# A six-layer attention network on one core: VectorE's last rotary product ahead of the refining steps, and two buffers for the rounded weight pieces, made in steps 6 to 11 of a layer

## Chip, core and metric

The program runs on one core of a Trainium2 chip. The metric is device time in microseconds. The median of three runs of the kernel before is 2939.37 us (2938.77 to 2940.89).

## What is computed

A cross-attention layer with exponential gates comes first (the "opening" below); it takes about 5% of the time and is not touched. Then six layers run on 64 sequences of 64 tokens with 128 features each. Per layer, in the reference's words:

```python
qkv = shift_tokens(x) @ Wqkv                      # 128 -> 3 * 1024
q, k, v = split(qkv)                              # 16 heads of 64
q = l2norm(q) * qs;  k = l2norm(k) * ksc          # rows of length one
q = q*cos*scale + rotate_half(q)*sin*scale        # rotary, with a growing scale
k = k*cos/scale + rotate_half(k)*sin/scale
out = local_attention(q, k, v) @ Wo               # window of 32, softmax over 64
x = out + x
h = layernorm(shift_tokens(x)) @ W1 + b1          # 128 -> 2 * 341
x = (a * gelu(gate)) @ W2 + b2 + x
```

All of it is float32.

## The kernel before

**Tiling.** Two sequences, 128 tokens, are a tile; two tiles are a pair. A layer has 16 pairs, the program 96. The work of a pair is spread over several steps: in step k TensorE projects pair k to q, k and v, transposes and attends pair k-1, makes the output product of pair k-2 (L854), and runs the feed-forward part of pairs k-3 and k-4. Each engine has its own function `step(k, q, L)` with its order written out by hand; q is the step's number in the layer, and steps run on over layer boundaries. Engines meet by semaphores alone, and each waits in its own order.

**Rounded weights.** The projection is made of three products in a rounded format: rounded tokens by rounded weights (w_hi), by the rest of the weights (w_lo), and the rest of the tokens by w_hi. Each layer's weights are so split into w_hi and w_lo, in six pieces of 512 columns. For the next layer this is done while the present one runs, from w_raw, one piece a step, in steps FIRST_CUT to FIRST_CUT + 5 (4 to 9). ScalarE casts a piece of w_raw to w_cut (`cut_hi_at`, L1124), as the third thing of its step, ahead of the exponent of the softmax (`exponent`, L1175). GpSimd subtracts w_cut from w_raw (`cut_lo_at`, L516), late in its step, between a sum of rotary parts (L489) and the second softmax scaling (`normalise`, L507). SyncE writes both to w_parts in DRAM (`put_parts`, L353 and L355). There is one w_cut, so ScalarE waits before a cast until the piece before has been put and subtracted:

```python
if i > 0 or later(L):
    act.wait_ge(hi_put, 96 * L + 16 * i)
    act.wait_ge(lo_cut, 6 * L + i)
nc.scalar.copy(w_cut[:], w_raw[:, sl]).then_inc(hi_cut, 1)
```

SyncE's queue runs in order: for each layer it puts the twelve parts, loads the raw weights of the layer after the next, fetches w_hi and w_lo when the last pair of the layer has been projected (`get_parts`), and then loads wo, w1 and w2 (`next_layer`), each behind the last use of the old ones; the w2 load (L376) stands behind the layer's last down product, which TensorE makes in step 3 of the following layer. Only then come the puts of the following layer.

**Norm and rotary part.** For each of eight chunks of q and k of a pair (two tiles a, four chunks u) ScalarE squares the chunk, VectorE sums the squares (L1502) and multiplies the chunk by the cosine and sine tables (`rotary`, L1515, from the accumulator bank to the arena), and GpSimd adds the two products (`rotary_sum`, L489). When all eight sums of a pair are there, VectorE refines an inverse square root in nine small steps on 128 x 64 numbers (`newton_ops`, L1547 to L1566) and GpSimd scales the eight chunks with the result, rinv (`scale_qk`, L498). TensorE then transposes them (L793); the first of these transposes also needs the bank that the last rotary product reads. VectorE's step ends like this:

```python
sum_squares(k, 1, 2)
rotary(k, 1, 2)
sum_squares(k, 1, 3)
newton_ops(k)
rotary(k, 1, 3)
ffn_hidden(k - 3, 0)
```

At the start of a layer VectorE also makes the layer's rotary tables (`new_tables_at`, L1653) before the first rotary product of the step. Other lines that are spoken of: L576 and L841, the products with v; L1184, the evacuation of the transposed probabilities.

Of the kernel before, what the change touches and what calls it, by code (L numbers as in the profile page):

```python
# [7 lines left out]
F32 = mybir.dt.float32  # L8
# [12 lines left out]
NQUAD = NTILE // 2  # L21
# [11 lines left out]
WCOL = [0, INNER, 512, INNER + 512, 2 * INNER, 2 * INNER + 512]  # L33
UNITS = 8
NEWTON = 9
FIRST_CUT = 4
PAIRS = DEPTH * NQUAD
TILES = DEPTH * NTILE

# [30 lines left out]
def transformer_program(nc, x, ctx_in, wgate, bgate, outnorm, wqkv, qscale, kscale, wo, w1, w2, vec,  # L70
                        rot_c, band_c, causal_c, out):
    with ExitStack() as stack:
        def sb(name, shape, dt=F32):
            return stack.enter_context(nc.sbuf_tensor(name, shape, dt))
# [4 lines left out]
        def sem(name):  # L79
            return stack.enter_context(nc.semaphore(name))  # L80
# [40 lines left out]
        w_raw = sb("w_raw", [128, 3 * INNER])  # L121
        w_hi = sb("w_hi", [128, 3 * INNER], F32R)
        w_lo = sb("w_lo", [128, 3 * INNER], F32R)
        w_cut = sb("w_cut", [128, 512], F32R)
        w_parts = nc.dram_tensor("w_parts", (2, 6, 128, 512), F32, kind="Internal").ap()
        wo_s = sb("wo_s", [128, 8, 128])
        w1_raw = sb("w1_raw", [128, 2 * FF])
# [104 lines left out]
        resid, xs_half, xs_ready, fx_ready, fn_step, h_ready, ffn_done = map(  # L232
            sem, ("resid", "xs_half", "xs_ready", "fx_ready", "fn_step", "h_ready", "ffn_done"))
        wlo_done, tabs_ready, vec_ready = sem("wlo_done"), sem("tabs_ready"), sem("vec_ready")
        hi_cut, lo_cut, hi_put, lo_put = sem("hi_cut"), sem("lo_cut"), sem("hi_put"), sem("lo_put")
        w_in = [sem(f"w_in{u}") for u in range(6)]
        ld_bias, bias_mm, gain_ready, w1_ready = sem("ld_bias"), sem("bias_mm"), sem("gain_ready"), sem("w1_ready")
        add_done, rv_done, pn_ready, xlo_half = sem("add_done"), sem("rv_done"), sem("pn_ready"), sem("xlo_half")
# [82 lines left out]
        @block.sync  # L321
        def _(sp):
            xv = x.rearrange("(p t) d -> t p d", t=TOK)
            cv = ctx_in.rearrange("(p t) d -> t p d", t=TOK)
            for k, (first, end) in enumerate(PIECES):
                sl = slice(first * 512, end * 512)
                sp.dma_start(g3(xtok[:, sl], D), xv[:, 4 * first:4 * end, :]).then_inc(ld_x[k], 16)
                sp.dma_start(g3(ctok[:, sl], D), cv[:, 4 * first:4 * end, :]).then_inc(ld_ctx[k], 16)
                if k == 0:
                    sp.dma_start(wg[:], wgate.rearrange("(k p) g -> p k g", p=128)).then_inc(ld_gate, 16)  # L330
                    sp.dma_start(bg[:], bgate.partition_broadcast(128)).then_inc(ld_gate, 16)
            sp.dma_start(onorm[:], outnorm.partition_broadcast(128)).then_inc(ld_small, 16)
            sp.dma_start(causal[:], causal_c).then_inc(ld_small, 16)
            sp.dma_start(vecs_all[:], vec).then_inc(ld_vec, 16)
            sp.dma_start(w1_raw[:], w1[0]).then_inc(ld_w1, 16)
            for layer in range(1, DEPTH):
                sp.dma_start(w1_all[layer], w1[layer]).then_inc(ld_bias, 16)
            sp.dma_start(rot_base[:], rot_c).then_inc(ld_tab, 16)
            sp.dma_start(band_f[:], band_c).then_inc(ld_tab, 16)
            for k, src in enumerate((qscale, kscale)):  # L340
                rep = src.partition_broadcast(128)
                sp.dma_start(scales[:, :, k, :], rep).then_inc(ld_tab, 16)
            sp.dma_start(w_raw[:], wqkv[0]).then_inc(ld_wqkv, 16)
            sp.dma_start(wo_s[:], wo[0]).then_inc(ld_wo, 16)
            sp.dma_start(w2_s[:], w2[0]).then_inc(ld_w2, 16)
            def put_parts(L):

                for i in range(6):
                    sl = slice(WCOL[i], WCOL[i] + 512)
                    sp.wait_ge(hi_cut, 6 * L + i + 1)  # L350
                    if L > 0:
                        sp.wait_ge(w_in[i], 32 * L)
                    sp.dma_start(w_parts[0, i], w_cut[:].bitcast(F32)).then_inc(hi_put, 16)  # L353
                    sp.wait_ge(lo_cut, 6 * L + i + 1)
                    sp.dma_start(w_parts[1, i], w_raw[:, sl]).then_inc(lo_put, 16)  # L355
                sp.wait_ge(hi_put, 96 * L + 96)
                sp.wait_ge(lo_put, 96 * L + 96)

            def get_parts(L):

                for u in range(6):
                    sl = slice(WCOL[u], WCOL[u] + 512)
                    sp.wait_ge(qkv_mm, 6 * NTILE * L + 6 * NTILE - 5 + u)
                    sp.dma_start(w_hi[:, sl].bitcast(F32), w_parts[0, u]).then_inc(w_in[u], 16)
                    sp.dma_start(w_lo[:, sl].bitcast(F32), w_parts[1, u]).then_inc(w_in[u], 16)

            def next_layer(L):

                sp.wait_ge(wo_mm, NQUAD * L + NQUAD)
                sp.dma_start(wo_s[:], wo[L + 1]).then_inc(ld_wo, 16)  # L370

                sp.wait_ge(vec_ready, L + 1)
                sp.wait_ge(w1_ready, L + 1)
                sp.dma_start(w1_raw[:], w1[L + 1]).then_inc(ld_w1, 16)
                sp.wait_ge(w2_mm, NQUAD * L + NQUAD)
                sp.dma_start(w2_s[:], w2[L + 1]).then_inc(ld_w2, 16)  # L376

            sp.wait_ge(whi_done, 6)
            sp.wait_ge(wlo_done, 6)
            sp.dma_start(w_raw[:], wqkv[1]).then_inc(ld_wqkv, 16)  # L380
            for L in range(DEPTH - 1):
                put_parts(L)
                if L < DEPTH - 2:
                    sp.dma_start(w_raw[:], wqkv[L + 2]).then_inc(ld_wqkv, 16)
                get_parts(L)
                next_layer(L)
            ov = out.rearrange("(p t) d -> t p d", t=TOK)
            for k in range(UNITS):

                sp.wait_ge(end_add, k + 1)  # L390
                sp.dma_start(ov[:, 4 * k:4 * k + 4, :], g3(xtok[:, k * 512:(k + 1) * 512], D)).then_inc(stored, 16)
            sp.wait_ge(stored, 16 * UNITS)
# [3 lines left out]
        def _(pool):  # L396
# [113 lines left out]
            def cut_lo_at(q, L, cut):  # L510

                if cut and FIRST_CUT <= q < FIRST_CUT + 6:
                    i = q - FIRST_CUT
                    sl = slice(WCOL[i], WCOL[i] + 512)
                    pool.wait_ge(hi_cut, 6 * L + i + 1)
                    gps.tensor_tensor(w_raw[:, sl], w_raw[:, sl], w_cut[:].bitcast(F32), ALU.subtract).then_inc(lo_cut, 1)  # L516

            def step(k, q, L, cut=False):

# [39 lines left out]
            for u in range(1, 4):  # L559
                rotary_sum(0, 0, u, hoisted=True)  # L560
            for L in range(DEPTH):
                for q in range(10):
                    step(NQUAD * L + q, q, L, L < DEPTH - 1)
                for q in range(10, NQUAD):
                    step(NQUAD * L + q, q, L)
            for q in range(2):
                step(PAIRS + q, NQUAD + q, DEPTH)
# [397 lines left out]
        def _(act):  # L965
# [148 lines left out]
            def cut_hi_at(q, L, cut):  # L1114

                if cut and FIRST_CUT <= q < FIRST_CUT + 6:
                    i = q - FIRST_CUT
                    sl = slice(WCOL[i], WCOL[i] + 512)
                    if i == 0:
                        act.wait_ge(ld_wqkv, 16 * L + 32)  # L1120
                    if i > 0 or later(L):
                        act.wait_ge(hi_put, 96 * L + 16 * i)
                        act.wait_ge(lo_cut, 6 * L + i)
                    nc.scalar.copy(w_cut[:], w_raw[:, sl]).then_inc(hi_cut, 1)  # L1124

            def stationary_hi(p, a, j, settled, hoisted=False):

# [190 lines left out]
                    scale_w1(0)  # L1318
            act.wait_ge(x1_kept, UNITS)
            for L in range(DEPTH):  # L1320
                for q in range(10):
                    step(NQUAD * L + q, q, L, L < DEPTH - 1)
                for q in range(10, NQUAD):
                    step(NQUAD * L + q, q, L)
            for q in range(5):
                step(PAIRS + q, NQUAD + q, DEPTH)
# [3 lines left out]
        def _(dve):  # L1330
# [346 lines left out]
            def step(k, q, L):  # L1677

                new_tables_at(k, opening(q, 0), L)
                rotary(k, 0, 0)  # L1680
                sum_squares(k, 0, 0)
                rotary(k, 0, 1)
                sum_squares(k, 0, 1)
                ffn_hidden(k - 4, 1)
                rotary(k, 0, 2)
                rotary(k, 0, 3)
                row_max(k - 1, 0)
                ffn_hidden(k - 4, 2)
                row_shift(k - 1, 0)
                sum_squares(k, 0, 2)  # L1690
                sum_squares(k, 0, 3)
                row_sum(k - 1, 0)
                rotary(k, 1, 0)
                row_inverse(k - 1, 0)
                row_max(k - 1, 1)
                ffn_scale(k - 3)
                row_shift(k - 1, 1)
                rotary(k, 1, 1)
                residual(k - 2, local(q, 2))
                row_sum(k - 1, 1)  # L1700
                row_inverse(k - 1, 1)
                sum_squares(k, 1, 0)
                ffn_residual(k - 4, local(q, 4))
                new_vectors_at(k - 3, opening(q, 3), L)
                sum_squares(k, 1, 1)
                sum_squares(k, 1, 2)
                rotary(k, 1, 2)
                sum_squares(k, 1, 3)
                newton_ops(k)
                rotary(k, 1, 3)  # L1710
                ffn_hidden(k - 3, 0)
                end_adds_at(q, L)

# [53 lines left out]
```

## Time and profile before

| | |
|---|---|
| median of three runs | 2939.37 us |
| the profiled execution | 2940.01 us, its span 2938.2 us |
| TensorE matmul, weight load | 2803.2 us (95%), 2290.8 us (78%) |
| VectorE | 2619.1 us (89%) |
| GpSimd | 2366.9 us (81%) |
| ScalarE | 2281.2 us (78%) |
| DMA | 62.36 MB, 21 GB/s on the mean |
| granted TensorE clock, mean | 0.983 |

In the profile PE is TensorE's matmul, PEld its weight load (it overlaps), DVE is VectorE, ACT ScalarE, POOL GpSimd, SP SyncE. A row of a timeline gives the start in us from the span's start, the duration in us, engine, line, operation, output<-inputs, shapes and a count; in brackets stands how long the engine was idle before it and what ended that. A row of windows gives a stretch, its length, and the busy time and number of instructions of each engine in it, then the granted clock (1.00 is full speed), and DMA's share and GB/s.

### The profile page before, as it was taken

What the parts mean: (1) busy time and instruction counts of PE and PEld (TensorE: products, weight loads), DVE (VectorE), ACT (ScalarE), POOL (GpSimd) and SP (SyncE); (2) the same over time, 40 slices, a digit from 0 to 9 for tenths busy, and PEclk for the clock granted to TensorE, in tenths of its full rate; (3) what the DMA queues carried; (4) which work ended last, traced back from release to release, by engine and by line L of the source; (5) the groups of instructions that cost most, each with busy time, mean ns of one, the idle gap of its engine ahead of it and who ended that gap; (6) DMA issues with size and microseconds to landing.
All of it is one profiled execution on the core that took longest, in us unless ns stands there. A gap on an engine that the chain in (4) does not pass through costs nothing.

```text
span 2938.2 us, 98320 instructions
## 1 busy us (share of the span) xinstructions
PE 2803.2 (95%) x39235; PEld 2290.8 (78%) x39235; DVE 2619.1 (89%) x3947; ACT 2281.2 (78%) x4224; POOL 2366.9 (81%) x2215
## 2 busy tenths in 40 slices
PE   7788999998999999999999899999899999999997
PEld 4667788887778887778888778888777888888886
DVE  4688899998899998889999789999889999999995
ACT  3566788887878887788887788888777888888885
POOL 3787888887888887888888788888788888888883
PEclk9899999999999999999999999999999999999999
DMA  4000000100000010010010000010000001000001
GB/s 128 25 5 23 17 27 2 45 14 23 16 34 2 2 57 16 16 41 2 2 45 14 30 16 27 2 45 14 22 16 13 2 2 57 5 2 2 2 2 30
DMA packets 37318, 62.36 MB, mean 21 GB/s; under 512 B 5248, under 2 KB 18560, under 8 KB 36096
## 3 DMA queue, kind: packets, MB, share of 16 engines
q1 hardware_dynamic: 36864, 56.06, 5.7%
q8 instruction: 315, 5.16, 0.8%
q14 instruction: 139, 1.14, 0.1%
HBM read 38.23 MB, written 17.83 MB: 19 GB/s over the span
## 4 chain that ended last, share of the span: by engine, by line
PE 72%; POOL 11%; issue 10%; ACT 4%; DVE 3%; DMA 1%; POOLq 0%; SPq 0%; ACTq 0%; DVEq 0%
PE o L854 9%; POOL arena L489 6%; PE o L841 6%; PE s L810 5%; PE o L793 5%; PE s L823 5%; PE p L883 4%; PE p L793 4%; PE p L714 4%; PE p L715 4%; PE p L716 4%; PE p L896 3%; POOL arena L498 2%; PE s L883 2%; PE o L716 2%
## 5 line engine op out<-in xcount | busy, mean ns | idle before, releaser
L489 POOL TENSOR_TENSOR arena<-arena 128x512 f32<-128x512 f32 x768 | 974.9, 1286 | 18.4 <-DVE arena L1515 2.2
L498 POOL TENSOR_TENSOR arena<-arena,rinv 128x512 f32<-128x512 f32 x768 | 778.6, 1046 | 204.2 <-DVE rinv L1566 204.2
L507 POOL TENSOR_TENSOR es<-es,sinv 128x1024 f32<-128x1024 f32 x192 | 365.4, 1903 | 219.6 <-DVE sinv L1607 219.6
L1502 DVE TENSOR_REDUCE ss<-sq 128x8 f32<-128x512 f32 x768 | 498.9, 670 | 4.9 <-ACT sq L1147 4.7
L1175 ACT ACTIVATE es<-es 128x1024 f32<-128x1024 f32 x192 | 203.3, 1059 | 199.7 <-DVE es L1590 194.7
L854 PE MATMUL o<-oT,wo_s 128*128 128x256 f32 x1536 | 357.1, 385 | 0.0
L1515 DVE TENSOR_TENSOR arena<-p,tabs 128x1024 f32<-128x1024 f32 x288 | 350.1, 1216 | 3.5 <-ACT sq L1147 3.5
L1515 DVE TENSOR_TENSOR arena<-o,tabs 128x1024 f32<-128x1024 f32 x288 | 350.4, 1217 | 0.1
L1598 DVE TENSOR_REDUCE ssum<-es 128x16 f32<-128x1024 f32 x192 | 233.4, 1216 | 101.6 <-ACT es L1175 101.5
L854 PEld LDWEIGHTS o<-oT,wo_s 128*128 128x128 f32 x1536 | 284.0, 190 | 41.2
L714 PE MATMUL p<-w_hi,xs_hi 128*128 128x512 f32 x576 | 292.2, 507 | 4.5 <-DVE xT L1646 3.4
L1581 DVE TENSOR_REDUCE smax<-s 128x16 f32<-128x1024 f32 x192 | 229.2, 1194 | 56.6 <-PE s L810 56.6
L1184 ACT COPY pT<-s 128x1024 f32<-128x1024 f32 x192 | 194.3, 1012 | 70.4 <-PE s L823 63.3
L1515 DVE TENSOR_TENSOR arena<-t,tabs 128x1024 f32<-128x1024 f32 x192 | 233.3, 1215 | 7.3 <-ACT sq L1147 7.3
L793 PE MATMUL o<-ident,arena 128*128 128x128 f32 x1536 | 236.4, 277 | 2.8 <-DVE arena L1515 2.3
L793 PEld LDWEIGHTS p<-ident,arena 128*128 128x128 f32 x1536 | 191.4, 141 | 58.9 <-issue 3.8
L793 PE MATMUL p<-ident,arena 128*128 128x128 f32 x1536 | 231.5, 273 | 4.6 <-DVE arena L1515 3.3
L1590 DVE TENSOR_TENSOR es<-s,smax 128x1024 f32<-128x1024 f32 x192 | 232.6, 1212 | 0.2
L841 PE MATMUL o<-pT,vt 64*64 64x64 f32 x12288 | 230.9, 226 | 0.0
L715 PE MATMUL p<-w_lo,xs_hi 128*128 128x512 f32 x576 | 230.8, 401 | 0.0
L810 PEld LDWEIGHTS s<-kT,qT 64*64 64x64 f32 x12288 | 196.6, 134 | 43.4 <-issue 43.4
L716 PE MATMUL p<-w_hi,xs_lo 128*128 128x512 f32 x576 | 228.7, 397 | 0.0
(239 smaller groups left out, 6905.4 us busy)
## 6 DMA issues: line engine op xcount, KB each, us to landing
w_raw<-in_wqkv SPq DMA_DIRECT2D x6, 1536.0 KB, 6.7
w_parts<-w_cut SPq DMA_DIRECT2D x30, 256.0 KB, 2.0
w_parts<-w_raw SPq DMA_DIRECT2D x30, 256.0 KB, 2.1
w_hi<-w_parts SPq DMA_DIRECT2D x30, 256.0 KB, 3.0
w_lo<-w_parts SPq DMA_DIRECT2D x30, 256.0 KB, 3.9
wo_s<-in_wo SPq DMA_DIRECT2D x6, 512.0 KB, 3.7
out_x<-xtok SPq DMA_DIRECT2D x8, 256.0 KB, 2.8
w_raw<-in_w SPq DMA_DIRECT2D x6, 341.0 KB, 4.1
```

What stands on the lines that cost most here:

```text
L489: gps.tensor_tensor(total, cosine, sine[:, :, ::-1, :], ALU.add).then_inc(add_done, 1)
L498: gps.tensor_tensor(g3(ad[:, c, :], DH), g3(ad[:, c, :], DH), bc(rinv[:, 8 * c:8 * c + 8], DH), ALU.mult).then_inc(rv_done, 1)
L507: gps.tensor_tensor(g3(es[:, a, :], S), g3(es[:, a, :], S), bc(sinv[:, a, :], S), ALU.mult).then_inc(pn_ready, 1)
L714: mm(bk[:], xh, wh, start=True, stop=False)
L715: mm(bk[:], xh, wl, start=False, stop=False)
L716: mm(bk[:], xl, wh, start=False, stop=True).then_inc(qkv_mm, 1)
L793: last = nc.tensor.transpose(bk[:, k * 128:(k + 1) * 128], ad[:, 4 * a + u, k * 128:(k + 1) * 128], ident[:])
L810: last = mm(SC[h][HALVES[x], c:c + 64], qT[HALVES[h], a, K, s * 64:s * 64 + 64], kT[HALVES[h], a, K, s * 64:s * 64 + 64], start=False, sto ...
L841: last = mm(OT[s][HALVES[h], K * 64:K * 64 + 64], vt[HALVES[s], a, hd * DH:(hd + 1) * DH], pT[HALVES[s], a, c:c + 64], start=True, stop=True)
L854: last = mm(WOB[:, 0:256], wo_s[:, k, :], oT[:, k, :], start=(k == 0), stop=(k == 7))
L1502: v.tensor_reduce(ss[:, 8 * c:8 * c + 8], g3(sq[:, u, :], DH), AX_X, ALU.add).then_inc(ss_red, 1)
L1515: tt(both, twice, table, ALU.mult).then_inc(rope_done, 1)
```

## The change

VectorE's step now makes the rotary product of the pair's last chunk ahead of the nine refining steps. w_cut becomes two buffers, used in turn; the put semaphore becomes one for each buffer, and ScalarE waits, before the cast of piece i, for put and subtraction of piece i-2. FIRST_CUT goes from 4 to 6, so that the pieces are made in steps 6 to 11 of a layer; the loops that carry the cuts run to 12.

```diff
-FIRST_CUT = 4
+FIRST_CUT = 6
-        w_cut = sb("w_cut", [128, 512], F32R)
+        w_cut = [sb(f"w_cut{k}", [128, 512], F32R) for k in range(2)]
-        hi_cut, lo_cut, hi_put, lo_put = sem("hi_cut"), sem("lo_cut"), sem("hi_put"), sem("lo_put")
+        hi_cut, lo_cut, lo_put = sem("hi_cut"), sem("lo_cut"), sem("lo_put")
+        hi_put = [sem(f"hi_put{k}") for k in range(2)]
@@ SyncE, put_parts
-                    sp.dma_start(w_parts[0, i], w_cut[:].bitcast(F32)).then_inc(hi_put, 16)
+                    sp.dma_start(w_parts[0, i], w_cut[i % 2][:].bitcast(F32)).then_inc(hi_put[i % 2], 16)
...
-                sp.wait_ge(hi_put, 96 * L + 96)
+                for k in range(2):
+                    sp.wait_ge(hi_put[k], 48 * L + 48)
@@ GpSimd, cut_lo_at
-                    gps.tensor_tensor(w_raw[:, sl], w_raw[:, sl], w_cut[:].bitcast(F32), ALU.subtract).then_inc(lo_cut, 1)
+                    gps.tensor_tensor(w_raw[:, sl], w_raw[:, sl], w_cut[i % 2][:].bitcast(F32), ALU.subtract).then_inc(lo_cut, 1)
@@ GpSimd and ScalarE, the loop over steps
-                for q in range(10):
+                for q in range(12):
                     step(NQUAD * L + q, q, L, L < DEPTH - 1)
-                for q in range(10, NQUAD):
+                for q in range(12, NQUAD):
@@ ScalarE, cut_hi_at
-                    if i > 0 or later(L):
-                        act.wait_ge(hi_put, 96 * L + 16 * i)
-                        act.wait_ge(lo_cut, 6 * L + i)
-                    nc.scalar.copy(w_cut[:], w_raw[:, sl]).then_inc(hi_cut, 1)
+                    if i > 1 or later(L):
+                        act.wait_ge(hi_put[i % 2], 48 * L + 16 * (i // 2))
+                        act.wait_ge(lo_cut, 6 * L + i - 1)
+                    nc.scalar.copy(w_cut[i % 2][:], w_raw[:, sl]).then_inc(hi_cut, 1)
@@ VectorE, step
                 sum_squares(k, 1, 3)
+                rotary(k, 1, 3)
                 newton_ops(k)
-                rotary(k, 1, 3)
                 ffn_hidden(k - 3, 0)
```

## Rows read from the trace of the kernel before

**Rows 1.** The page, part 1: busy time, share and instructions of each engine.

```profile
PE 2803.2 (95%) x39235; PEld 2290.8 (78%) x39235; DVE 2619.1 (89%) x3947; ACT 2281.2 (78%) x4224; POOL 2366.9 (81%) x2215
```

**Rows 2.** Windows: length, busy PE, PEld, DVE, ACT, POOL, clock, DMA share, GB/s.

```profile
895.59:923.21 27.62, 27.62 (x390) 22.85 (x384) 26.43 (x40) 22.94 (x43) 23.53 (x22) 1.00 0.01 2
...
2537.71:2869.16 331.45, 331.45 (x4614) 274.17 (x4608) 317.53 (x470) 275.12 (x503) 282.73 (x265) 1.00 0.01 3
...
680.88:716.87 35.99, 30.13 (x391) 24.98 (x385) 27.26 (x41) 23.55 (x44) 25.18 (x24) 0.91 0.08 29
716.87:748.39 31.52, 29.32 (x389) 24.12 (x384) 26.45 (x40) 23.46 (x44) 24.80 (x23) 0.95 0.05 19
748.39:779.05 30.66, 28.05 (x390) 22.77 (x384) 26.54 (x40) 23.47 (x44) 24.64 (x23) 1.00 0.05 19
...
1033.69:1062.04 28.35, 27.88 (x391) 22.75 (x385) 27.45 (x42) 23.05 (x43) 23.75 (x22) 1.00 0.31 103
...
220.93:653.04 432.11, 417.96 (x5762) 343.83 (x5755) 397.52 (x587) 346.85 (x636) 361.24 (x337) 0.99 0.07 22
```

**Rows 3.** The tile view of w_cut: who waited for it, us in all, times.

```profile
  POOL w_raw L516: 124.9, 21
  DMA w_parts<-w_cut: 38.0, 4
```

**Rows 4.** Timeline of a long step, 779.05 to 809.70: ScalarE, GpSimd, TensorE.

```profile
785.22 0.62 ACT L1124 CAST w_cut<-w_raw 128x512 fp32r<-128x512 f32 x1 [5.94 <-POOL w_raw L516]
...
783.86 1.27 POOL L516 TENSOR_TENSOR w_raw<-w_raw,w_cut 128x512 f32<-128x512 f32 x1
...
787.84 0.16 PE L576 MATMUL o<-identb 128*128 128x1 bf16 x1 [2.20 <-ACT pT L1184]
```

**Rows 5.** Timeline around the longest wait of layer 1: SyncE, ScalarE.

```profile
687.50 0.33 SPq L376 DMA_DIRECT2D w_s<-in_w  x1
687.93 0.38 SPq L353 DMA_DIRECT2D w_parts<-w_cut  x1
...
690.71 0.62 ACT L1124 CAST w_cut<-w_raw 128x512 fp32r<-128x512 f32 x1 [9.51 <-DMA w_parts<-w_cut]
```

**Rows 6.** Timeline of ordinary steps: the holes of ScalarE and GpSimd.

```profile
1009.04 1.06 ACT L1175 ACTIVATE es<-es 128x1024 f32<-128x1024 f32 x1 [2.73 <-DVE es L1590]
...
901.48 1.90 POOL L507 TENSOR_TENSOR es<-es,sinv 128x1024 f32<-128x1024 f32 x1 [1.03 <-DVE sinv L1607]
...
905.61 1.28 POOL L489 TENSOR_TENSOR arena<-arena 128x512 f32<-128x512 f32 x1
909.07 6.06 POOL L498 TENSOR_TENSOR arena<-arena,rinv 128x512 f32<-128x512 f32 x6 [2.18 <-DVE rinv L1566]
```

**Rows 7.** Timeline of the same step: VectorE's refining steps and TensorE's weight load.

```profile
905.01 0.69 DVE L1502 TENSOR_REDUCE ss<-sq 128x8 f32<-128x512 f32 x1
905.73 1.22 DVE L1547 TENSOR_SCALAR ss<-ss 128x64 f32<-128x64 f32 x1
906.98 0.20 DVE L1551 TENSOR_SCALAR nwt<-ss 128x64 int32<-128x64 int32 x1
...
908.76 0.23 DVE L1566 SCALAR_TENSOR_TENSOR rinv<-nwt 128x64 f32<-128x64 f32 x1
908.91 1.22 DVE L1515 TENSOR_TENSOR arena<-p,tabs 128x1024 f32<-128x1024 f32 x1
...
910.48 0.59 PEld L793 LDWEIGHTS p<-ident,arena 128*128 128x128 f32 x4
```

**Rows 8.** Timeline of pair 2's refining: VectorE's second op, GpSimd's sum.

```profile
204.48 1.26 DVE L1551 TENSOR_SCALAR nwt<-ss 128x64 int32<-128x64 int32 x1
...
204.41 1.29 POOL L489 TENSOR_TENSOR arena<-arena 128x512 f32<-128x512 f32 x1
```

**Rows 9.** Timeline where layer 2 opens: VectorE's tables, TensorE's stop.

```profile
1048.54 0.96 DVE L1653 TENSOR_TENSOR tabs<-rot_base,scales 128x256 f32<-128x256 f32 x1
...
1052.62 0.66 PE L793 MATMUL o<-ident,arena 128*128 128x128 f32 x4 [0.47 <-DVE arena L1515]
```

More of the change, by code:

```diff
@@ L1320, in _ @@
             for L in range(DEPTH):
-                for q in range(10):
+                for q in range(12):
                     step(NQUAD * L + q, q, L, L < DEPTH - 1)
-                for q in range(10, NQUAD):
+                for q in range(12, NQUAD):
                     step(NQUAD * L + q, q, L)
```

## The prediction

> **What bounds the kernel now.** The page comes first: TensorE is busy for 95% of the span, VectorE for 89% [rows 1]. An average of that kind hides stages, so the windows come next, each cut from the start of one pair's output product to the start of the next. An ordinary step lasts 27.62 us and TensorE is busy for all of it, at granted clock 1.00; twelve such steps in a row in the last layer, which cuts no weights, take 331.45 us, again all busy [rows 2]. TensorE is then the limit, and a cheaper VectorE or GpSimd step cannot shorten it. Other steps are longer and have holes in TensorE: in layer 1 the steps that start at 680.88, 716.87 and 748.39 take 35.99, 31.52 and 30.66 us [rows 2]. The last length comes three times in a layer, so layer 1 loses 8.37 + 3.90 + 3 x 3.04 = 21.4 us there. They are the steps around the weight cutting.
>
> Who waits is told by the tile view of w_cut: ScalarE's cast sat idle 124.9 us behind GpSimd's subtraction and 38.0 us behind a put [rows 3]. The timeline shows how that reaches TensorE. In such a step ScalarE stands 5.94 us, to 785.22, for GpSimd's subtraction (783.86 to 785.13) before it casts the next piece into the one w_cut. Behind that cast in ScalarE's order stands the exponent of the softmax, and behind that the row sums, normalise, the transposes and the evacuation for which TensorE stops 2.20 us [rows 4]. The cast of piece i+1 stands at a step's head, the subtraction of piece i late in the GpSimd step before: with one buffer they form a loop. The first stop of a layer is another matter: at 690.71 the cast had waited 9.51 us for a put that SyncE issued at 687.93, right behind a w2 load at 687.50 which waits for the former layer's last down product [rows 5].
>
> **Part 1: two buffers.** Nothing is added to the work: 30 casts of 0.62 us, 30 subtractions of 1.27 us [rows 4] and the same puts remain. Piece i now waits for the put and the subtraction of piece i-2, two steps back, some 55 us before (2 x 27.62). Queued behind the cast are the exponent and its chain as before, but nothing should make it wait. The cast itself lies in a hole: without a cut, ScalarE idles 2.73 us before that exponent [rows 6], and 0.62 fits. The subtraction lies on GpSimd before the second normalise, where 1.03 us are idle; the subtraction can begin where that hole begins, so 1.27 - 1.03 = 0.24 us go over. This shifts the last sum of the step (905.61 + 1.28 = 906.89) to 907.13 and is covered by the 2.18 us in which GpSimd waits for rinv [rows 6]. If that cover went, up to 1.27 us a cutting step would be paid, 30 x 1.27 = 38 us; a gain is excluded, as no work leaves. I take 0.
>
> SyncE's queue keeps its order. A put of piece i+1 still stands behind the put of the remainder of piece i, but ScalarE asks for that put a step later than it is made; a put takes at most 2.8 us (687.93 to the cast at 690.71, [rows 5]) and is hidden.
>
> **Part 2: steps 6 to 11.** The cuts, their subtractions and their puts (12 DMAs a layer) move two steps later, some 55 us. On SyncE they are then wanted after the w2 load [rows 5] instead of before it, so the 9.51 us wait goes. They stay ahead of the load of the next raw weights and of the fetching of the parts at the layer's end, four steps after the last cut. Nothing else of ScalarE, GpSimd or SyncE moves past them.
>
> Together the cutting steps should take 27.62 us. Layers 1 to 4 each lose 21.4 us, four times 85.6. In layer 0 the fifteen steps from 220.93 take 432.11 us [rows 2]; 15 x 27.62 = 414.30 and 0.73 for the layer change (below) leave 17.1.
>
> **Part 3: the last rotary product ahead of the refining steps.** VectorE's last sum of squares ends at 905.70; the nine refining ops follow, ending at 908.99 with rinv, and then the rotary product of 1.22 us [rows 7]. The worry is that rinv comes 1.22 us later, as GpSimd's eight scalings and then TensorE's transposes wait for it. But the first refining op, on 64 columns, lasts 1.22 us and ends at 906.95, 0.06 after GpSimd's sum ends at 906.89 [rows 6, 7]. In pair 2 the first op ran before GpSimd's sum began, and there the second lasted 1.26 us, to 205.74, 0.04 after GpSimd's sum (204.41 + 1.29) [rows 8]. So the long time is a wait for GpSimd's instruction, in whichever of these two ops it falls. The rotary product from 905.70 to 906.92 then fills that wait. Behind it the first op ends at the earliest at 906.95 as now, at the latest 0.03 + 0.20 after 906.92, at 907.15 (0.20 is the second op's time where nothing holds it [rows 7]): rinv comes 0 to 0.2 us later, 0.25 at most in a cutting step, where GpSimd's sum ends at 907.13. TensorE's first transpose of these scalings is loaded at 910.48; the first scaling ends about 910.08 (909.07 + 6.06/6) [rows 6, 7], and with 0.08 for the hand-over there are about 0.3 us to spare. I take 0 in ordinary and in cutting steps, with 0.1 x 30 = 3 us as the upper end for the latter.
>
> The Trainium skill ("SBUF — State Buffer", section "Who interferes with whom") tells of the same thing as a lock: VectorE's tensor_scalar, and its ops with two SBUF inputs, share a port pair with GpSimd, and whoever comes second stands until the first has finished. By that rule the delay is what the two rows give; without it the op would really cost 1.22 us and the third rival below would hold.
>
> VectorE gains about 1.1 us a step: the product's 1.22 us behind rinv go, and rinv is 0 to 0.2 us later. In an ordinary step this buys nothing, TensorE being full. It does where a layer opens: VectorE also makes the new tables there (0.96 us), its second rotary product is late, and TensorE stops 0.47 us for it [rows 9]; that step takes 28.35 us, 0.73 over [rows 2]. With VectorE 1.1 us ahead the stop goes. Five openings: 5 x 0.73 = 3.6 us; bounds 0 and 3.6, and I take 3.6 because 1.1 is over 0.47.
>
> While the pipeline fills and drains TensorE is not full, and there a later rinv costs. In four pairs (the first three, the last) it can come up to 1.22 us later, 4.9 us; where GpSimd's sum holds the op as in rows 8 it is near 0.2. I take 0.5 in all, near the row, and -2 as the lower end, as the fill also loses stops.
>
> **Sum.** The profiled execution took 2940.01 us, 1.8 over its span, 0.6 above the median. 2940.0 - 85.6 - 17.1 - 3.6 + 0.5 = 2834.2; less the 0.6, 2833.6, so 2834.
>
> **Rivals.** *First: GpSimd's subtraction becomes the late one.* For it: 1.27 us on an engine with 3.2 us of holes a step, and only 0.3 us to spare behind rinv. Against: the holes lie right behind it. Price 0.3 to 1.0 us in 30 steps, 9 to 30 us: 2843 to 2864.
>
> *Second: the change doesn't do what it says*, because the cast still waits, say for a put that SyncE holds back behind a remainder. If half of the 102.7 us of stops stays, 2885; if all, 2936. Against: every put and subtraction asked for was made a step or more before.
>
> *Third, on the other side: rinv comes a whole product later in every step.* Place: the refining ops, GpSimd's scalings, TensorE's first transposes. Price: 1.22 - 0.3 = 0.9 us of stop in some 93 steps. A stop costs more than its length, as weight loads have to start anew: 0.47 us cost 0.73 at an opening [rows 2, 9], 1.55 times. So 0.9 x 1.55 x 93 = 130 us and 2964. It makes the kernel slower once a step loses over 1.13 us (105.8/93). For it: the first op's 1.22 us in most steps. Against: rows 8.
>
> On this rival the Trainium skill's "TensorE: Matmul & The Clock Gate" ("HAM oscillation — how this bites in real kernels") would be harsher: pauses between groups of matmuls put the engine back to its lower clock. The trace agrees for long stops alone: a mean clock of 0.91 in the step of the 9.51 us wait, between the levels of 1.2 and 2.4 GHz, but 1.00 in the 30.66 us steps, which stop 2.20 us [rows 2, 4].
>
> **Chances.** Forecast 0.86, first rival 0.06, second 0.04, third 0.04. About 0.2% is what a measurement of this kernel can tell from no change: faster 0.95, the same 0.01 (all stops stay), slower 0.04. The range goes from 2831 (the fill's lower end) to 2846, which takes in 3 us of cutting steps, openings that stay (3.6), the fill's 4.4 and the first rival's near end.
>
> **What would show it.** Right: every step of layers 1 to 4 is 27.62 us but for about 0.2 us at an opening; ScalarE's cast has no wait behind GpSimd or a put; the first refining op, now behind the rotary product, lasts at most 0.3 us; rinv stands as far ahead of the transposes as now. Wrong: holes in TensorE at steps 6 to 11 before the evacuation of the probabilities (second rival) or before the first transposes (first rival, in these steps alone; third, in all).

## The result, and the profile after

The kernel after takes 2836.47 us (median of 4 runs, 2834.47 to 2839.16) against 2939.07 us of the kernel before beside it (2937.51 to 2940.89): a ratio of 0.9651, interval 0.9635 to 0.9668. The forecast was 2834, with a range of 2831 to 2846. The profiled execution took 2834.47 us, its span 2832.4, where the sum had given 2834.2 for it.

The page of the kernel after, part 1, answers to [rows 1]:

```profile
PE 2772.9 (98%) x39235; PEld 2272.5 (80%) x39235; DVE 2535.4 (90%) x3947; ACT 2280.3 (81%) x4224; POOL 2365.8 (84%) x2215
```

ScalarE and GpSimd do the same work in less time, so their shares rise. VectorE's busy time fell by 83.7 us with no instruction less: what the page had counted as work was in part waiting.

Windows of the kernel after: an ordinary step; a cutting step of layer 1; the step of layer 1 in which VectorE also takes over the layer's new weight vectors (step 3); the opening of layer 2; and the whole stretch from the 2nd to the 94th output product, 92 steps without fill and drain. They answer to [rows 2]:

```profile
881.78:909.40 27.62, 27.62 (x391) 22.86 (x385) 25.48 (x40) 22.94 (x43) 23.65 (x23) 1.00 0.01 3
...
716.06:743.68 27.62, 27.62 (x391) 22.86 (x385) 25.66 (x40) 23.45 (x44) 24.65 (x23) 1.00 0.06 21
...
660.52:688.44 27.92, 27.83 (x391) 22.79 (x385) 26.26 (x41) 23.13 (x43) 23.66 (x23) 1.00 0.03 9
...
992.26:1019.91 27.65, 27.65 (x390) 22.83 (x384) 26.48 (x42) 22.97 (x43) 23.65 (x22) 1.00 0.34 108
...
218.79:2762.17 2543.38, 2542.36 (x35330) 2101.01 (x35323) 2358.65 (x3603) 2128.63 (x3898) 2202.75 (x2055) 1.00 0.06 19
```

The same stretch of the kernel before:

```profile
220.93:2869.16 2648.23, 2568.76 (x35329) 2115.49 (x35322) 2441.20 (x3603) 2128.91 (x3897) 2203.80 (x2055) 0.99 0.06 18
```

A cutting step now lasts as long as one without a cut, 27.62 us, and TensorE is busy for all of it. The whole stretch is 104.85 us shorter, and of its 2543.38 us TensorE is busy for 2542.36. The opening lost its 0.7 us; the step of the new vectors takes 27.92 us, 0.30 over an ordinary one, which was not forecast.

The tile view of w_cut in the kernel after, where [rows 3] had listed 162.9 us of waits:

```profile
L518 POOL TENSOR_TENSOR w_raw<-w_raw,w_cut x30: 1268/1277/1292, 278.4 to 2186.4; 128x512 f32<-128x512 f32 x30
its engine sat idle before it (us, times) until:
who waited for it (us, times):
```

Nothing stands under either heading: the loop between ScalarE and GpSimd is gone. The subtraction lasts what it did.

The timeline of an ordinary step of the kernel after (it starts at 881.78), against [rows 6, 7]:

```profile
891.20 0.69 DVE L1504 TENSOR_REDUCE ss<-sq 128x8 f32<-128x512 f32 x1
891.80 1.22 DVE L1517 TENSOR_TENSOR arena<-p,tabs 128x1024 f32<-128x1024 f32 x1
892.93 0.21 DVE L1549 TENSOR_SCALAR ss<-ss 128x64 f32<-128x64 f32 x1
...
894.96 0.23 DVE L1568 SCALAR_TENSOR_TENSOR rinv<-nwt 128x64 f32<-128x64 f32 x1
...
896.54 1.23 DVE L1517 TENSOR_TENSOR arena<-t,tabs 128x1024 f32<-128x1024 f32 x1 [0.96 <-ACT sq L1149]
...
891.80 1.29 POOL L491 TENSOR_TENSOR arena<-arena 128x512 f32<-128x512 f32 x1
895.26 3.05 POOL L500 TENSOR_TENSOR arena<-arena,rinv 128x512 f32<-128x512 f32 x3 [2.18 <-DVE rinv L1568]
...
896.66 0.59 PEld L795 LDWEIGHTS p<-ident,arena 128*128 128x128 f32 x4
...
896.66 0.40 PE L718 MATMUL o<-w_hi,xs_lo 128*128 128x512 f32 x1
896.90 0.60 PE L795 MATMUL p<-ident,arena 128*128 128x128 f32 x4
```

The first refining op fell from 1.22 to 0.21 us, and ends at 893.14, 0.05 us behind GpSimd's sum (891.80 + 1.29 = 893.09). From the start of the last sum of squares to the end of rinv it is 3.99 us (891.20 to 895.19); before it was 3.98 (905.01 to 908.99, [rows 7]). In an ordinary step the product costs rinv nothing. What VectorE gains turns up as 0.96 us of idle time before its next rotary product, behind ScalarE's square. The last three rows, TensorE's, are used further down.

In a cutting step (it starts at 743.68) GpSimd's sum comes a little later, and the first refining op still waits for it:

```profile
754.83 0.38 DVE L1549 TENSOR_SCALAR ss<-ss 128x64 f32<-128x64 f32 x1
...
753.87 1.28 POOL L491 TENSOR_TENSOR arena<-arena 128x512 f32<-128x512 f32 x1
```

In all thirty of these steps the op lasts 0.36 to 0.39 us, over the 0.3 us that the prediction gave as a sign of being right. rinv comes 0.17 us later there than in an ordinary step, and TensorE does not stop for it.

### The profile page after: what moved, and what is told of

It reads as the page before. It is cut to its first block, busy times and chain, and to the rows that moved or that the text cites. A ratio compares the mean times of both kernels' runs of the same rounds, so it can differ in the third digit from the quotient of the medians.

```text
span 2832.4 us, 98320 instructions
## 1 busy us (share of the span) xinstructions
PE 2772.9 (98%) x39235; PEld 2272.5 (80%) x39235; DVE 2535.4 (90%) x3947; ACT 2280.3 (81%) x4224; POOL 2365.8 (84%) x2215
## 4 chain that ended last, share of the span: by engine, by line
PE 94%; issue 2%; POOL 2%; DVE 1%; ACT 1%; DMA 0%; SPq 0%; POOLq 0%; ACTq 0%; DVEq 0%
PE o L856 12%; PE s L812 7%; PE o L843 7%; PE o L795 6%; PE p L795 6%; PE p L885 6%; PE s L825 6%; PE p L716 5%; PE p L717 5%; PE p L718 5%; PE p L898 4%; PE s L885 3%; PE o L718 2%; PE o L716 2%; PE o L717 2%; PE t L716 2%
## 5 line engine op out<-in xcount | busy, mean ns | idle before, releaser
L1158 ACT COPY vt<-p 128x512 f32<-128x512 f32 x288 | 161.6, 596 | 78.6 <-PE o L843 78.6
```

## The experiments

Their times stand beside runs of the kernel before on the same chip: a median of 2937.35 us for the first four, 2937.65 for the last three. As the median of the kernel before moves by some 1.5 us from one set of runs to the next (2939.07 above), "stretch" below is always the span from the 2nd to the 94th output product of the profiled execution.

**The rotary product alone.** The kernel before, with one line moved.

```diff
                 sum_squares(k, 1, 3)
+                rotary(k, 1, 3)
                 newton_ops(k)
-                rotary(k, 1, 3)
```

> The kernel before with one edit: VectorE's last rotary product of a pair ahead of the nine refining steps. Theory A (the product fits into the time in which the first refining step waits for GpSimd's sum, and helps only where a layer opens): the cutting steps keep 36.0, 31.5 and 30.65 us, the opening step falls from 28.35 to about 27.65 us, five times 0.7 = 3.5 us; the step in which VectorE also takes over the new vectors grows by about 0.3 us, five times 1.5 us. In all 1 to 4 us less than before, 2935 to 2938 us. Theory B (rinv comes a whole product later in every step): some 1.4 us more in each of 93 steps, about 3065 us.

Measured: 2938.01 us (2934.45 to 2939.56), ratio 1.0 (0.9991 to 1.0009). Its windows: the step of layer 1 with the new vectors (35.99 before), the second step after it (30.66 before), the opening of layer 2 (28.35 before), and the stretch:

```profile
677.08:713.34 36.26, 30.41 (x391) 25.25 (x385) 26.62 (x41) 23.67 (x44) 25.20 (x24) 0.91 0.08 29
...
744.87:776.20 31.33, 29.13 (x390) 24.06 (x384) 25.56 (x40) 23.44 (x44) 24.79 (x23) 0.95 0.05 19
...
1030.88:1058.52 27.64, 27.64 (x390) 22.83 (x385) 26.47 (x42) 22.96 (x43) 23.64 (x22) 1.00 0.33 109
...
217.66:2866.01 2648.35, 2572.33 (x35329) 2120.12 (x35322) 2361.05 (x3603) 2128.90 (x3897) 2203.75 (x2055) 0.99 0.06 18
```

The 1 to 4 us less that were expected did not come. The five openings win 3.4 us, and it is given back: 1.0 us in the five steps with new vectors (0.10 to 0.29 each), 2.0 in three cutting steps whose mean clock is 0.95 instead of 1.00 (31.31 to 31.33 us instead of 30.65), and some 0.5 in small pieces, most of them in the other cutting steps. The stretch differs from that of the kernel before by 0.12 us. VectorE's busy time fell by 80 us for nothing, since the stops stay. The third rival, slower by a product in every step, is out.

**The two buffers alone.** The kernel after with the pieces in steps 4 to 9 and the product in its old place.

```diff
-FIRST_CUT = 6
+FIRST_CUT = 4
-                rotary(k, 1, 3)
                 newton_ops(k)
+                rotary(k, 1, 3)
```

(The loops that carry the cuts run to 10 again.)

> The kernel before with two buffers for the rounded pieces, but still made in steps 4 to 9, and the rotary product in its old place. Theory A (one buffer makes the loop; with two, piece 1 asks for no put at all, so the put behind the w2 load is not waited for either): all cutting steps at 27.62 us, 2939 - 102.7 = 2836 us, and the openings still at 28.35 us. Theory B (the shift to step 6 is what takes the 9.5 us wait away, as the forecast had it): the loop's 3 us go, and in layers 1 to 4 the rest of the first two stops (8.4 + 3.9 - 6.0 = 6.3 us) stays, about 2861 us.

Measured: 2838.34 us (2834.41 to 2841.34), ratio 0.9663 (0.9649 to 0.9677). Windows of layer 1's first cutting step (the later ones take 27.62 us) and the stretch:

```profile
663.89:691.66 27.77, 27.77 (x391) 22.71 (x384) 26.98 (x41) 23.63 (x44) 24.87 (x24) 1.00 0.11 37
...
221.02:2767.38 2546.36, 2543.17 (x35328) 2100.29 (x35322) 2437.84 (x3603) 2128.53 (x3897) 2203.58 (x2055) 1.00 0.06 19
```

SyncE's timeline at the first cut:

```profile
670.51 0.33 SPq L378 DMA_DIRECT2D w_s<-in_w  x1
670.94 0.90 SPq L354 DMA_DIRECT2D w_parts<-w_cut  x1
```

101.87 us of the stretch's 104.85 go with the buffers alone. The first put still stands right behind the w2 load on SyncE, as in [rows 5], and nobody waits for it: the second piece has a buffer of its own.

**The shift alone.** The kernel before, pieces in steps 6 to 11, one buffer.

```diff
-FIRST_CUT = 4
+FIRST_CUT = 6
```

(The loops run to 12.)

> The kernel before with the pieces made in steps 6 to 11, with one buffer, and the rotary product in its old place. Theory A (the loop through one buffer costs 3.02 us whenever a piece follows another): no wait of 9.5 us, but five stops of 3.02 us a layer in place of 21.4 us in layers 1 to 4 and 17.1 us in layer 0: 4 x 6.3 + 2.0 = 27 us less than before, 2912 us; ScalarE's casts still wait for GpSimd's subtraction, 25 times about 5.9 us. Theory B (the stop comes from the place of the cut in the layer): steps 6 to 11 at 27.62 us, about 2836 us.

Measured: 2924.52 us (2921.95 to 2927.69), ratio 0.9958 (0.9943 to 0.9973). Who waited, by the tile view of w_cut:

```profile
  POOL w_raw L516: 148.7, 25
```

Windows of the first, third and fourth of layer 1's five long steps, and the stretch:

```profile
731.86:763.74 31.88, 29.46 (x390) 24.13 (x384) 26.69 (x40) 23.60 (x44) 24.76 (x23) 0.95 0.05 18
...
795.29:826.62 31.33, 29.13 (x391) 24.05 (x384) 26.51 (x40) 23.45 (x44) 24.79 (x23) 0.95 0.05 18
826.62:857.28 30.66, 28.05 (x390) 22.79 (x384) 26.53 (x40) 23.46 (x44) 24.63 (x23) 1.00 0.05 20
...
216.90:2851.28 2634.38, 2570.79 (x35330) 2117.44 (x35323) 2440.54 (x3603) 2129.33 (x3898) 2203.93 (x2055) 0.99 0.06 19
```

TensorE's timeline in the first of them:

```profile
740.64 0.16 PE L576 MATMUL o<-identb 128*128 128x1 bf16 x1 [2.19 <-ACT pT L1184]
```

The waits for a put are gone from the tile view, as Part 2 said, and 25 for the subtraction are there, all that one buffer can bring in five layers. Only 13.85 us of the stretch go. A layer still loses 17.97 us (4.26 + 3.93 + 3.71 + 3.04 + 3.03 over 27.62), against 21.4 before; the 15.1 expected took all five at 30.65, so the 2912 us were not reached. So the shift is worth 13.85 us with one buffer, and with two, 1.06 (2546.36 against 2545.30 of the next run).

**Everything but the rotary product.** The kernel after, the product in its old place.

```diff
-                rotary(k, 1, 3)
                 newton_ops(k)
+                rotary(k, 1, 3)
```

> The changed kernel with the rotary product back behind the refining steps. Theory A (the product's new place gains 0.7 us at each of five openings and loses 0.3 us in one step of each of five layers and about 1 us at the end): within 2 us of the changed kernel, and the openings at 28.35 us again, the step after the new vectors at 27.62 us. Theory B (VectorE's 1.1 us are gained in every step): some 90 us more than the changed kernel. Theory C (the cutting steps need the 1.1 us that VectorE gained to stay at 27.62 us): up to 30 us more.

Measured: 2834.85 us (2831.06 to 2836.51), ratio 0.9648 (0.9632 to 0.9664). Windows of the step with new vectors, the opening of layer 2, and the stretch (the cutting steps take 27.62 us):

```profile
661.83:689.46 27.63, 27.63 (x390) 22.77 (x384) 26.83 (x41) 23.04 (x43) 23.68 (x23) 1.00 0.03 9
...
993.28:1021.62 28.34, 27.87 (x390) 22.75 (x385) 27.44 (x42) 23.04 (x43) 23.75 (x22) 1.00 0.32 104
...
219.48:2764.78 2545.30, 2542.45 (x35328) 2100.58 (x35323) 2436.71 (x3603) 2128.55 (x3898) 2203.90 (x2055) 1.00 0.06 19
```

The buffers and the shift take 102.93 us off the stretch, the move of the product another 1.92: five openings at 28.34 or 28.35 instead of 27.65 (-3.5), five steps with new vectors at 27.63 instead of 27.92 (+1.5). Such a difference shows in the steps of the traces alone; the medians of the two kernels stand the other way round, 1.6 us apart, with overlapping runs.

**A second product ahead of the refining.** The kernel after with one more rotary product of the same size, into a part of the arena that is free then (`again`; its body is left out).

```diff
                 rotary(k, 1, 3)
+                again(k)
                 newton_ops(k)
```

> The changed kernel with a second rotary product of the same size ahead of the refining steps (into a part of the arena that is free at that time; the output stays the same). The first product fills the wait for GpSimd's sum; the second has no cover left. Theory A (TensorE's first transposes stand about 0.25 us behind rinv, 0.1 us in cutting steps; what goes beyond is a stop in every step): rinv 1.13 us later, some 0.9 us a step in 93 steps, 85 us more than the changed kernel (2921 us) if a stop costs its own length, 130 us more (2966 us) if it costs 1.55 times that, as the stop at a layer's opening did. Theory B (GpSimd's scaling has more to spare than these 0.25 us): within 10 us of the changed kernel.

Measured: 2905.86 us (2903.92 to 2912.78), ratio 0.9897 (0.988 to 0.9913). Window of an ordinary step:

```profile
903.24:931.57 28.33, 27.82 (x391) 22.78 (x385) 26.45 (x41) 23.24 (x43) 23.53 (x23) 1.00 0.01 3
```

Timeline of that step (lines from 1517 on have moved: the second product is L1526, rinv L1577):

```profile
912.65 0.69 DVE L1504 TENSOR_REDUCE ss<-sq 128x8 f32<-128x512 f32 x1
...
914.39 1.22 DVE L1526 TENSOR_TENSOR arena<-p,tabs 128x1024 f32<-128x1024 f32 x1
915.52 0.18 DVE L1558 TENSOR_SCALAR ss<-ss 128x64 f32<-128x64 f32 x1
...
917.53 0.23 DVE L1577 SCALAR_TENSOR_TENSOR rinv<-nwt 128x64 f32<-128x64 f32 x1
...
917.84 3.04 POOL L500 TENSOR_TENSOR arena<-arena,rinv 128x512 f32<-128x512 f32 x3 [3.29 <-DVE rinv L1577]
...
918.99 0.42 PEld L795 LDWEIGHTS p<-ident,arena 128*128 128x128 f32 x4 [0.91 <-issue]
...
918.12 0.40 PE L718 MATMUL o<-w_hi,xs_lo 128*128 128x512 f32 x1
919.02 0.63 PE L795 MATMUL p<-ident,arena 128*128 128x128 f32 x4 [0.51 <-POOL arena L500]
```

This is the third rival made to happen. Nothing covers the second product: from the sum of squares to the end of rinv it is now 5.11 us (912.65 to 917.76), 1.12 more, and the first transposes start 15.78 us after the step's start (919.02 - 903.24) where they started at 15.12 (896.90 - 881.78), 0.66 us late. So 0.46 of the 1.12 us were to spare behind rinv, not the 0.3 of Part 3. The step is 0.71 us longer and the stretch 67.6, less than the 85 to 130 that were expected.

The profile calls only 0.51 of these 0.66 us idle. In an unbroken row the transposes start 0.16 us before the matmul ahead of them ends by the profile (896.90 against 896.66 + 0.40); idle time is counted from that end. The weight load, 0.24 us ahead of its matmul in an unbroken row (896.66, 896.90), is 0.03 ahead behind the stop (918.99, 919.02), and the four transposes take 0.03 longer (0.63 against 0.60).

**The subtraction twice.** The kernel after with one more subtraction in every cutting step, made first, into w1_raw, which is free then.

```diff
+                    pool.wait_ge(w1_ready, L + 1)
+                    since(pool, lo_cut, 6 * L + i)
+                    gps.tensor_tensor(w1_raw[:, 0:512], w_raw[:, sl], w_cut[i % 2][:].bitcast(F32), ALU.subtract)
                     gps.tensor_tensor(w_raw[:, sl], w_raw[:, sl], w_cut[i % 2][:].bitcast(F32), ALU.subtract).then_inc(lo_cut, 1)
```

> The changed kernel with GpSimd's subtraction made twice in every cutting step, the first time into a buffer that is free then (1.27 us more on GpSimd in each of 30 steps; the output stays the same). Theory A (the first subtraction has used up nearly all the room: the second softmax scaling behind it may come some 0.15 us later before TensorE's transposes wait): about 1.1 us of stop, 1.1 to 1.7 us a cutting step, 33 to 50 us more than the changed kernel, 2869 to 2886 us. Theory B, the forecast's own words (the 2.18 us in which GpSimd waits for rinv cover what goes over): the cutting steps stay at 27.62 us, 2836 us.

Measured: 2864.47 us (2864.16 to 2865.35), ratio 0.9752 (0.9738 to 0.9767). Window of a cutting step (ordinary ones take 27.62 us):

```profile
752.86:781.43 28.57, 27.82 (x391) 22.78 (x385) 26.64 (x40) 23.45 (x44) 25.93 (x25) 1.00 0.06 21
```

Timeline of the cutting step (the second subtraction is L521, the probabilities' transposes L828):

```profile
758.92 1.27 POOL L521 TENSOR_TENSOR w_raw<-w_raw,w_cut 128x512 f32<-128x512 f32 x1
760.16 1.89 POOL L509 TENSOR_TENSOR es<-es,sinv 128x1024 f32<-128x1024 f32 x1
762.20 1.06 PE L828 MATMUL s<-ident,es 128*128 128x128 f32 x8 [0.75 <-POOL es L509]
```

The same transposes in the cutting step of the kernel after that starts at 743.68:

```profile
752.10 1.03 PE L825 MATMUL s<-ident,es 128*128 128x128 f32 x8
```

This is the first rival made to happen, and it shows where GpSimd's subtraction is felt first: at the second normalise, behind which TensorE transposes the probabilities, and only later at rinv. The normalise starts 1.24 us later in its step than in the kernel after (7.30 us after the step's start against 6.06), the transposes 0.92 us later (9.34 against 8.42). So 0.32 us were still to spare there with one subtraction. The step is 0.95 us longer, of which the profile calls 0.75 idle, and the stretch 28.8: less than the 33 to 50 that were expected, as those took the room to be 0.15.

**The product late in one step of a layer.** The kernel after, but in step 3 of layers 1 to 5, where VectorE takes over the new vectors, the product stays behind the refining.

```diff
+                last = opening(q, 3) and later(L)
-                rotary(k, 1, 3)
+                if not last:
+                    rotary(k, 1, 3)
                 newton_ops(k)
+                if last:
+                    rotary(k, 1, 3)
```

> The changed kernel, but in step 3 of layers 1 to 5, where VectorE also takes over the new vectors, the last rotary product stays behind the refining steps. Theory A (there VectorE is late, GpSimd's sum has already ended, and the product is not hidden): the one step of 27.92 us in each of these layers falls to 27.63 us and the openings stay at 27.65 us: 1.5 us less in all, which the times can hardly tell and the windows can. Theory B (the 0.3 us come from elsewhere): that step stays at 27.92 us.

Measured: 2832.98 us (2832.15 to 2835.23), ratio 0.9646 (0.9631 to 0.966). Windows of the step with new vectors, the opening of layer 2, and the stretch:

```profile
661.22:688.85 27.63, 27.63 (x390) 22.78 (x385) 26.83 (x41) 23.04 (x43) 23.70 (x23) 1.00 0.03 9
...
992.67:1020.31 27.64, 27.64 (x391) 22.84 (x385) 26.48 (x42) 22.96 (x43) 23.64 (x22) 1.00 0.35 108
...
219.50:2761.41 2541.91, 2541.41 (x35330) 2100.91 (x35323) 2361.12 (x3603) 2128.30 (x3898) 2202.97 (x2055) 1.00 0.06 19
```

Both gains are kept, and the stretch is 1.47 us shorter than after the change, five times 0.29. It is the best of all the kernels here, by less than the times can tell from the kernel after.

## Why the prediction held, and where its steps missed

**The stops of the cutting, 102.7 us.** Held. Without the product's move 102.93 us go from the stretch, and the cast's waits with them.

**Which part does it.** Part 2 missed: it gave the end of the 9.51 us wait to the shift ("so the 9.51 us wait goes"). The shift alone does end it, but so do two buffers without the shift, since piece 1 then asks for no put that stands behind the w2 load. Given the buffers, the shift is worth 1.06 us. The total was unharmed, as it counted these stops once.

**The subtraction's cover.** The price, 0, held: cutting steps take 27.62. The cover was misplaced. Part 1 named "the 2.18 us in which GpSimd waits for rinv"; the subtraction stands ahead of the normalise, and the doubled one is late there first. In the kernel after the one subtraction starts the normalise 6.06 us after the step's start instead of 5.89, 0.17 later and not 0.24, with 0.32 left; so the room was about 0.5 us and not 2.18.

**The puts.** Part 1's "at most 2.8 us" for a put was too low: in the kernel after the puts of w_cut take up to 4.4 us from issue to landing. They are hidden all the same.

**rinv.** Held for ordinary steps (3.99 us against 3.98) and for cutting steps (0.17 later, 0.25 allowed for). The room behind it was sized too small: Part 3 measured 0.3 us to the start of the weight load at 910.48, but the load runs ahead of its matmul and can give that lead up; what the transposes have is some 0.45 us. It missed for one step in each of layers 1 to 5. There VectorE has the new vectors to take over and is late itself. The kernel after, at the start of layer 1:

```profile
671.28 1.21 DVE L1517 TENSOR_TENSOR arena<-p,tabs 128x1024 f32<-128x1024 f32 x1
672.41 0.18 DVE L1549 TENSOR_SCALAR ss<-ss 128x64 f32<-128x64 f32 x1
...
670.89 1.29 POOL L491 TENSOR_TENSOR arena<-arena 128x512 f32<-128x512 f32 x1 [0.31 <-POOL xs_lo L479]
```

GpSimd's sum ends at 672.18, ahead of the product's end at 672.49: there is less waiting left for the product to fill, and the first op runs in 0.18 us. rinv is ready 14.11 us after this step's start, against 13.77 in the last experiment, where the product stays behind, and 13.41 in an ordinary step. With 0.45 us to spare from 13.41 on, 13.77 fits and 14.11 is 0.25 late. These steps take 27.92 instead of 27.63; 5 x 0.29 = 1.5 us. The prediction had looked at the ordinary step and at pair 2 and set "0 to 0.2 us later" for all; in the kernel before these steps hid their room behind the 9.51 us stop (35.99, [rows 2]).

The Trainium skill ("SBUF — State Buffer", section "Who interferes with whom") says that a VectorE instruction with one SBUF input at most, outside the modes that take both of VectorE's port pairs, does not contend with GpSimd, while whichever comes second of two that want the shared pair stands until the first is through. The traces agree: the product, with one input in PSUM, lasts 1.22 us beside GpSimd's sum as it does elsewhere. In the kernel before, 90 of the 96 first refining ops last over 0.23 us; each began beside a running GpSimd instruction, and each ended 0.049 to 0.055 us behind it. The other six last 0.19 to 0.20 us.

**The openings, 5 x 0.73 = 3.6 us.** Held: 28.34 or 28.35 became 27.65, five times 0.69 to 0.70, 3.5 us. With the loss in the new vectors' steps the move is worth 1.9 us in the stretch.

**Fill and drain, +0.5 us.** Not settled. Until the 2nd output product it took 220.93 us before and 218.79 after, but 216.90 with the shift alone and 222.78 with two products. From the 94th to the end of the span it was 69.04 before, 70.23 after. Part of that is the clock: its mean in the fill was 0.88 before and 0.93 after, and between the last two output products there are 15.77 us at 0.94 in the kernel after and 14.80 at 1.00 before and without the move, and a kernel with the product in its old place, the buffers alone, had 16.34 at 0.90. The last experiment, with the move in all but five steps, had 14.81. So the move alone does not set it.

**The sum.** For the profiled execution: 2940.01 - 104.85 (forecast 106.3) - 2.14 in the fill + 1.19 in the drain + 0.26 around the span = 2834.47, against 2834.2. The closeness is in part luck, as the 1.5 us that were missed in the stretch were made up outside it, where 0.7 us went and 0.5 more had been forecast; no step explains that. The median is 2.5 us above 2834: of the four runs the profiled one was the shortest.

**The rivals.** The first and the second did not come about: no cutting step holds a stop for the subtraction or a put. Of the third, only the steps with new vectors show a trace. Its condition, a product that nothing covers, cost 0.71 us a step when it was made, 67.6 us in the stretch, about half of its 130. The room was 0.46 us and not 0.3, and the factor of 1.55 does not hold: the 0.9 us of the sum were already the lateness of TensorE's start, which costs about its own length (0.66 us late, 0.71 longer). Only the idle time that the profile shows is shorter. At 0.71 a step it would not have made this change slower, as that takes 1.13; the other side was further away than it looked.

## What to carry to other kernels

When two engines hand a single buffer back and forth, and their places for it lie apart in orders written by hand, a second buffer can take away the whole wait (here 101.9 of 104.9 us), and moving the work to other steps only what a queue adds to it; count which of the two a wait belongs to before giving a part its share. An instruction whose time is several times what its size wants, and which ends just behind another engine's, is waiting: a step that does not share that wait fits in front of it for nothing, but only in those steps in which the wait is there, so look at the odd steps of a layer as well as at the ordinary one. The length of an idle stretch is not the room of the work ahead of it; the room is that of the first consumer that stops, and a doubled instruction measures it, if the consumer's lateness is read from start to start and not from the idle time.

## What was not expected of the hardware

Stops of the same length did not cost the same. With the shift alone, layer 1's stops before the products with v are 2.19 to 2.20 us in each step, yet three steps in a row ran at a mean clock of 0.95 (31.88, 31.55, 31.33 us) and the next at 1.00 (30.66). Behind the first of these stops the transposes of the probabilities run slower:

```profile
743.33 1.91 PE L823 MATMUL s<-ident,es 128*128 128x128 f32 x8
```

The eight transposes take 1.06 us at full clock (L828 in the run with two subtractions) and 1.91 here, so part of the step ran at 1.2 instead of 2.4 GHz. The prediction had said that the trace bears out a fall of the clock "for long stops alone"; that was wrong, and [rows 2] showed it already: the step of 31.52 us has a mean clock of 0.95, and its stop, at 725.66, is of 2.20 us too. The Trainium skill ("TensorE: Matmul & The Clock Gate", section "HAM oscillation — how this bites in real kernels") has waits for a transfer between groups of matmuls put the engine back to its lower clock. These runs agree for some pauses of 2.2 us and not for others of the same length; what tells them apart was not tried. It is worth 0.67 us a step, and it took 2.0 of the 3.4 us that the product alone won at the openings; whether the edit or the single execution sets which steps fall was not tried.

A stop at full clock costs more than the idle time that the profile shows, but by a nearly fixed amount and not by a factor. Steps with 0.09, 0.47, 0.51 and 0.75 us of idle time (new vectors after; the opening of layer 2 before; two products; two subtractions) are 0.29, 0.70, 0.71 and 0.95 us longer than the same steps without it, so each costs 0.20 to 0.23 us more. About 0.16 of that is idle time that the profile does not count, and 0.03 the slower first transposes, as worked out under the second product. The prediction's reason, that weight loads have to start anew, is seen in the rows there, but accounts for the smaller part.
